# Turning gathered rows with SBUF moves and a VectorE block transpose in a routed-expert kernel

## What was changed

The seven TensorE transposes of a tile are gone. The gather lands in one of two slots; SyncE then issues four SBUF-to-SBUF moves, each taking a quarter of the columns (224) of all 128 partitions into 32 partitions of one of two other slots. One VectorE instruction transposes 32 x 32 blocks of that slot into the two PSUM banks that TensorE wrote before. The column order that results is interleaved by seven, so the fold reads its weights with a stride of seven numbers. ScalarE now makes the rounded part of the last two chunks and the copy of the seventh, which VectorE made before. VectorE takes the hidden copy ahead of the turned tile. GpSimd's loop is written out, reads its indices in place, and runs four tiles ahead instead of eight.

```diff
+RUN = KC * 32
+SLOT = 2
+QUART = 4
-LAG = 8
+LAG = 4
...
-        src_now = sb("src_now", [128, RING], U32)
-        dst_now = sb("dst_now", [128, RING], U32)
...
-        N_FILLED = 13
+        N_FILLED = 12
...
             for b in range(B):
                 sp.dma_start(columns_of[:, b, 1:H + 1, :].rearrange("w h k -> h w k"), windows(b * H, H)).then_inc(hoods_stored, 16)
+
+            def move(t):
+                sp.wait_ge(gathered[t % SLOT], 16 * (t // SLOT + 1))
+                if t < SLOT:
+                    sp.wait_ge(fold_ready, E * J - 3 + 2 * t)
+                    sp.wait_ge(filled, N_FILLED - 1 + t)
+                else:
+                    sp.wait_ge(hood_turned, t - 1)
+                for a in range(QUART):
+                    sp.dma_start(hoods_sb[a * 32:(a + 1) * 32, SLOT + t % SLOT, :].rearrange("p (t k) -> p t k", k=RUN),
+                                 hoods_sb[:, t % SLOT, a * RUN:(a + 1) * RUN]).then_inc(moved[t % SLOT], 16)
+
+            for t in range(TILES):
+                move(t)
             sp.wait_ge(hood_turned, TILES)
...
-            def gather(t, s, n, free):
-                if free:
-                    pool.wait_ge(hood_turned, t - RING + 1)
-                pool.tensor_copy(src_now[:, s:s + 1], src_idx[:, bass.ds(t, 1)]).then_inc(index_now, 1)
-                pool.wait_ge(index_now, n)
-                pool.nop(nofuse=True)
-                pool.indirect_dma_start(hoods_sb[:, s, 0:ROW], None, hoods[:, :],
-                                        bass.IndirectOffsetOnAxis(ap=src_now[:, s:s + 1], axis=0)).then_inc(gathered[s], 16)
-
-            def scatter(t, s, n):
+            def gather(t):
+                if t >= SLOT:
+                    pool.wait_ge(moved[t % SLOT], 16 * QUART * (t // SLOT))
+                pool.indirect_dma_start(hoods_sb[:, t % SLOT, 0:ROW], None, hoods[:, :],
+                                        bass.IndirectOffsetOnAxis(ap=src_idx[:, t:t + 1], axis=0)).then_inc(gathered[t % SLOT], 16)
+
+            def scatter(t):
                 pool.wait_ge(res_copied, t + 1)
-                pool.tensor_copy(dst_now[:, s:s + 1], dst_idx[:, bass.ds(t, 1)]).then_inc(index_now, 1)
-                pool.wait_ge(index_now, n)
-                pool.nop(nofuse=True)
-                pool.indirect_dma_start(mixed[:, :], bass.IndirectOffsetOnAxis(ap=dst_now[:, s:s + 1], axis=0),
-                                        res[:, s, :], None).then_inc(scattered[s], 16)
+                pool.indirect_dma_start(mixed[:, :], bass.IndirectOffsetOnAxis(ap=dst_idx[:, t:t + 1], axis=0),
+                                        res[:, t % RING, :], None).then_inc(scattered[t % RING], 16)
             pool.wait_ge(index_ready, 1)
...
                     pool.wait_ge(fold_ready, E * J - 2)
                     pool.memset(hoods_sb[:, 1, ROW:ROW + 1], 1.0).then_inc(filled, 1)
-                if t == RING - 2:
-                    pool.wait_ge(fold_ready, E * J)
-                    pool.memset(hoods_sb[:, RING - 2:RING, ROW:ROW + 1], 1.0).then_inc(filled, 1)
-                gather(t, t % RING, t + 1, t >= RING)
-            with pool.Fori(0, ROUNDS // RINGS) as n:
-                i = n * RINGS
-                for s in range(RINGS * RING):
-                    gather(LAG + i * RING + s, s % RING, LAG + i * 2 * RING + 2 * s + 1, True)
-                    scatter(i * RING + s, s % RING, LAG + i * 2 * RING + 2 * s + 2)
-            n = LAG + ROUNDS * 2 * RING
-            for t in range(ROUNDS * RING, TILES):
+                gather(t)
+            for t in range(TILES):
                 if t + LAG < TILES:
-                    n += 1
-                    gather(t + LAG, t % RING, n, True)
-                n += 1
-                scatter(t, t % RING, n)
+                    gather(t + LAG)
+                scatter(t)
...
                     if not first or t >= 2:
                         act.wait_ge(hid_ready, t - 1)
-                    act.activation(hood_r[:, s % 2, 0:KA, :], ps[:, 2 * (s % 2), :].rearrange("p (k i) -> p k i", i=128),
-                                   ACT.Copy).then_inc(hood_high, 1)
+                    first_bank, last_bank = (ps[:, 2 * (s % 2) + n, :].rearrange("p (k i) -> p k i", i=128) for n in range(2))
+                    act.activation(hood_r[:, s % 2, 0:KA, :], first_bank, ACT.Copy).then_inc(hood_high, 1)
+                    act.activation(hood_t[:, s % 2, :, :], last_bank[:, NEXT:KC - KA, :], ACT.Copy)
+                    act.activation(hood_r[:, s % 2, KA:KS, :], last_bank[:, 0:NEXT, :], ACT.Copy).then_inc(hood_high, 1)
                 if not first or t >= 1:
                     act.wait_ge(hid_ready, t)
...
                     if whole_by_dve(n - 2):
                         pe.wait_ge(whole_copied, n - 1 - (E * J - WHOLE_DVE))
-                v = wef_pool[m % 2] if by_pool(s) else wef[:, m % 2, :]
+                v = (wef_pool[m % 2] if by_pool(s) else wef[:, m % 2, :]).rearrange("p (m k) -> p k m", k=KC)
                 for k in range(KC):
                     if k == KA and before is not None:
                         low(before)
                     a = 4 + 2 * (n % 2) + (k >= KA)
-                    last = pe.matmul(ps[:, a, (k % KA) * 128:(k % KA + 1) * 128], v[:, k * 128:(k + 1) * 128], ident,
+                    last = pe.matmul(ps[:, a, (k % KA) * 128:(k % KA + 1) * 128], v[:, k, :], ident,
                                      start=k % KA == 0, stop=k % KA == KA - 1 or k == KC - 1, is_transpose=True)
                 last.then_inc(fold_ready, 1)
...
-            def turn_hood(t, s, i, free):
-                pe.wait_ge(gathered[s], 16 * (i + 1))
-                if free:
-                    pe.wait_ge(hood_copied, t - 1)
-                for k in range(KC):
-                    a = 2 * (s % 2) + (k >= KA)
-                    last = pe.transpose(ps[:, a, (k % KA) * 128:(k % KA + 1) * 128], hoods_sb[:, s, k * 128:(k + 1) * 128], ident)
-                last.then_inc(hood_turned, 1)
-
             def turn_hid(t, s, free):
                 pe.wait_ge(gelu_ready, t + 1)
...
                 last.then_inc(res_ready, 1)
-            def tile(t, s, i, first=False, drain=False):
+            def tile(t, s, first=False, drain=False):
                 hidden_e = expert_of(t - 1) if (not first or t >= 1) and (not drain or t == TILES) else None
                 project_e = expert_of(t - 2) if not first or t >= 2 else None
-                if not drain:
-                    turn_hood(t, s, i, not first or t >= 2)
                 if not first or t >= 2:
                     turn_hid(t - 2, s - 2, not first or t >= 3)
...
                     pe.wait_ge(next_low, E - SPLIT_FIRST)
                     pe.wait_ge(next_low_pooled, SPLIT_FIRST)
-                tile(t, t % RING, t // RING, True)
+                tile(t, t % RING, True)
             with pe.Fori(0, ROUNDS // RINGS) as n:
                 i = n * RINGS + HEAD // RING
                 for s in range(RINGS * RING):
-                    tile(i * RING + s, s % RING, i + s // RING)
+                    tile(i * RING + s, s % RING)
             for t in range(HEAD + ROUNDS * RING, TILES + 2):
-                tile(t, t % RING, t // RING, drain=t >= TILES)
+                tile(t, t % RING, drain=t >= TILES)
...
                 if not first or t >= 2:
                     e = dve.value_load(expert[0:1, bass.ds(t - 2, 1)], min_val=0, max_val=E - 1)
-                if not drain:
-                    dve.wait_ge(hood_turned, t + 1)
-                    if not first or t >= 2:
-                        dve.wait_ge(hid_ready, t - 1)
-                    first_bank, last_bank = (ps[:, 2 * (s % 2) + n, :].rearrange("p (k i) -> p k i", i=128) for n in range(2))
-                    dve.tensor_copy(hood_r[:, s % 2, KA:KS, :], last_bank[:, 0:NEXT, :]).then_inc(hood_next, 1)
-                    dve.tensor_copy(hood_t[:, s % 2, :, :], last_bank[:, NEXT:KC - KA, :])
-                    dve.wait_ge(hood_next, t + 1)
-                    dve.tensor_tensor(hood_r[:, s % 2, KS + KA:2 * KS, :], last_bank[:, 0:NEXT, :], hood_r[:, s % 2, KA:KS, :], ALU.subtract)
-                    dve.wait_ge(hood_high, t + 1)
-                    dve.tensor_tensor(hood_r[:, s % 2, KS:KS + KA, :], first_bank, hood_r[:, s % 2, 0:KA, :],
-                                      ALU.subtract).then_inc(hood_copied, 1)
                 if not first or t >= 2:
                     dve.wait_ge(hid_turned, t - 1)
                     if not first or t >= 4:
                         dve.wait_ge(res_ready, t - 3)
                     dve.tensor_copy(hid_t[:, s % 2, :], ps[:, 6, 0:INNER]).then_inc(hid_copied, 1)
+                if not drain:
+                    dve.wait_ge(moved[s % SLOT], 16 * QUART * (i * (RING // SLOT) + s // SLOT + 1))
+                    turned = ps[:, 2 * (s % 2):2 * (s % 2) + 2, :].rearrange("p n r -> p (n r)")[:, 0:ROWP]
```

(15 more changed lines are left out.)

## What the kernel has to compute

```python
def _expert(x, g, b, W1, B1, DW, BDW, W2, B2):          # INNER = 384
    xn = (x - mean) / jnp.sqrt(var + EPS) * g + b       # over channels
    h = einsum('bchw,ic->bihw', xn, W1) + B1
    h = depthwise_conv_3x3(h, DW, padding='SAME') + BDW
    h = gelu(h, approximate=False)
    return einsum('bihw,ci->bchw', h, W2) + B2
vals, idx = top_k(softmax(logits), 2)
tw = vals / vals.sum(-1)
x = x + (tw * outs_of_the_two_chosen_experts).sum()     # x is group-normed on the way in
x = x + _L1_conv_ref(_gn(x), ...)                       # spectral layer
```

## The kernel as it stood

| | before |
|---|---|
| time, median of 3 | 617.22 us |
| profiled execution, time | 617.4 us |
| its span | 615.6 us |
| TensorE busy | 513.6 us (83%) |
| VectorE busy | 318.4 us (52%) |
| ScalarE busy | 166.1 us (27%) |
| GpSimd busy | 260.9 us (42%) |

### Its profile

How to read it: one execution, slowest core, us unless ns; L and a number is a source line. 1 busy time by engine, 2 the same in 40 slices (tenths; PEclk the granted TensorE clock), 3 DMA queues, 4 the chain that set the end, 5 groups by cost and what they waited for, 6 DMA issues and landing times.

```text
span 615.6 us, 11356 instructions
## 1 busy us (share of the span) xinstructions
PE 513.6 (83%) x3201; PEld 467.2 (76%) x3202; DVE 318.4 (52%) x746; ACT 166.1 (27%) x333; POOL 260.9 (42%) x400
## 2 busy tenths in 40 slices
PE   0767655799999999999999999999999991467674
PEld 0656543699999999999999999999999981264542
DVE  3898999633443344433444344433444332965744
ACT  1156655221122211221122121221122212304255
POOL 0323634524434444434444444434434327963430
PEclk9978888699999999999999999999999995679879
DMA  8409400523222222222222332232322136100003
GB/s 228 139 19 198 96 1 1 175 91 98 88 77 97 98 94 81 84 97 97 87 78 93 97 94 78 87 97 89 99 75 92 43 87 225 82 1 1 0 0 103
DMA packets 17358, 53.30 MB, mean 87 GB/s; under 512 B 3844, under 2 KB 8580, under 8 KB 17110
## 3 DMA queue, kind: packets, MB, share of 16 engines
q0 software_dynamic: 7952, 35.23, 18.0%
q1 hardware_dynamic: 8644, 17.70, 10.4%
q10 hardware_dynamic: 738, 0.05, 0.1%
HBM read 42.84 MB, written 10.13 MB: 86 GB/s over the span
## 4 chain that ended last, share of the span: by engine, by line
PE 71%; DVE 18%; DMA 4%; issue 3%; ACT 2%; POOL 1%; ACTq 0%; DVEq 0%; SPq 0%; POOLq 0%
PE ps L845 56%; PE ps L973 9%; PE ps L981 4%; DVE arena L1320 2%; DMA lnb_sb<-in_ln_b 2%; DVE hood L1241 1%; DVE arena L1222 1%; DVE tile_e L1337 1%; DMA tail<-mixed 1%; DVE stats L1195 1%; DVE arena L1327 1%; PE ps L907 1%; DVE tvar L1254 1%; DMA hood<-hoods,src_now 1%; PE ps L1162 1%
## 5 line engine op out<-in xcount | busy, mean ns | idle before, releaser
L845 PE MATMUL ps<-wt_parts,hood_parts 128*128 x852 | 166.4, 344 | 0.0
L845 PEld LDWEIGHTS ps<-wt_parts,hood_parts 128*128 128x128 f32 x852 | 145.7, 190 | 0.0
L1424 DVE TENSOR_TENSOR loop_sb<-ps,b_sb 128x96 f32<-128x96 f32 x71 | 18.3, 258 | 184.6 <-PE ps L845 184.6
L735 ACT ACTIVATE loop_sb<-ps 128x384 f32<-128x384 f32 x71 | 34.9, 491 | 249.9 <-PE ps L845 249.9
L557 POOL DMA_INDIRECT mixed<-loop_sb,dst_now x71 | 70.7, 996 | 58.2 <-POOL dst_now L554 54.9
L549 POOL DMA_INDIRECT hood<-hoods,src_now x71 | 70.8, 997 | 54.0 <-POOL src_now L546 54.0
L973 PE MATMUL ps<-k_sb,hood 128*128 128x128 f32 x497 | 67.7, 277 | 9.2 <-POOL hood L568 7.2
L845 PEld LDWEIGHTS ps<-w_sb,loop_sb 128*128 128x128 f32 x426 | 58.6, 191 | 20.0 <-issue 1.3
L845 PE MATMUL ps<-wt_high,hood_parts 128*128 x284 | 72.3, 336 | 0.0
L973 PEld LDWEIGHTS ps<-k_sb,hood 128*128 128x128 f32 x497 | 57.6, 147 | 10.7 <-issue 9.4
L546 POOL COPY src_now<-src_idx 128x1 uint32 (+1 forms) x71 | 15.0, 211 | 113.6 <-PE ps L973 106.8
(11 more groups left out here) (242 smaller groups left out, 676.9 us busy)
## 6 DMA issues: line engine op xcount, KB each, us to landing
hoods<-turn SPq DMA_DIRECT2D x4, 1164.0 KB, 17.1
tail<-mixed SPq DMA_DIRECT2D x8, 384.0 KB, 6.1
arena<-in_x SPq DMA_DIRECT2D x4, 384.0 KB, 6.5
w_sb<-in_w SPq DMA_DIRECT2D x1, 1152.0 KB, 16.1
hood<-in_x SPq DMA_DIRECT2D x1, 1152.0 KB, 6.9
out<-hood SPq DMA_DIRECT2D x6, 192.0 KB, 2.1
hood<-hoods,src_now POOLq DMA_INDIRECT x71, 3.9
mixed<-loop_sb,dst_now POOLq DMA_INDIRECT x71, 2.3
```

What stands on the lines that cost most here:

```text
L735: act.activation(hid[:, (s - 1) % 2, :], ps[:, 4 + (s - 1) % 2, 0:INNER], ACT.Gelu).then_inc(gelu_ready, 1)
L845: return pe.matmul(o, lhsT, rhs, start=first, stop=last, **more)
L1424: dve.tensor_tensor(res[:, (s - 2) % RING, :], ps[:, 7, 0:C], b2_sb[:, bass.ds(e, 1), :].rearrange("p a c -> p (a c)"), ALU.add).then_inc( ...
```

## On the chip

The kernel now needs 5.8% more time.

| | before | after |
|---|---|---|
| time, median | 617.25 us (616.32 to 619.65) | 654.60 us (652.01 to 655.76) |
| ratio, 95% interval | | 1.0576 [1.0549, 1.0602] |
| span of the profiled execution | 615.6 us | 650.2 us |
| TensorE busy, 200 to 480 us | 278.8 of 280 us | 237.4 of 280 us |
| VectorE busy, 200 to 480 us | 114.6 us | 168.5 us |

The account below looks back on a forecast made before the run. The prediction took TensorE to bound the loop over 71 gathered tiles. From 617 us it took 54 for the transposes and added 3 for the start, 2 for strided fold reads and 2 for stalls: 570 us, range 560 to 602.

Parts of the forecast that it names:

- TensorE bounds the loop, and the seven transposes are on its path.: Loop over 71 gathered tiles: the chain of waits is TensorE alone, 5.50 us a tile, seven row transposes taking 0.76 us.
- Without them the tile falls from 5.50 to 4.74 us, 54 us in all.: Gathered-tile loop: removing seven TensorE transposes saves 0.76 us on each of 71 tiles, if nothing else takes over.
- Gather, move, next gather is one cycle per two tiles; it takes 8.2 us against 9.5, so it fits.: Two landing slots: gather lands after 3.9 us, four moves take some 4 us; with hand-over about 8.2 us.
- Contention can eat the slack, and I allow 2 us of stalls.: Loop transfers: moves double the bytes, contention may use up the cycle's slack; 2 us added to the kernel's time.
- The DMA share goes to perhaps 0.65.: DMA engines in the loop: doubled bytes raise their busy share from 0.2 to 0.3 to perhaps 0.65.
- The block transpose takes about 1.1 us.: VectorE in the loop: block transpose of 896 columns, estimated from copies at about 1.1 us, fitting within 4.74 us.
- The start costs about 3 us more, and the strided weight reads in the fold perhaps 2.: Before the loop: an added move and longer path to the first tile, about 3 us; strided fold reads, perhaps 2.
- The way to slower that was named: Loop moves sharing engines with the next gather take 8 us, cycle 12, tile 6.0, kernel about 653 us; slower 0.10.

## Review

### Why the prediction was wrong

The forecast was 570 us with a range of 560 to 602, and the kernel took 654.6 us, 5.8% more than before.

The main cause: in the changed kernel a landing slot is occupied by the gather, then by the issue and the transfer of four moves, and with two slots this cycle of 11.84 us serves only two tiles, 5.92 us a tile, against 5.48 before. With four landing slots (gathers six tiles ahead, and W2 of one expert for all to make room) the kernel took 592.7 us at 5.00 us a tile; with the same edits but two slots it took 663.5 us at 6.04 us a tile. The loss adds up: against TensorE's own 4.95 us the cycle cost 0.97 us a tile, 68 us; the transposes that went away brought 0.53 us a tile, 37 us; the start took 3.7 us more. That is 35 us, and the profiled spans differ by 34.6.

- **"TensorE bounds the loop, and the seven transposes are on its path."** Right. Once the slots were out of the way it came back as the limit: 275.5 of 280 us busy with four slots, with VectorE close behind.
- **"Without them the tile falls from 5.50 to 4.74 us, 54 us in all."** Mis-sized. In the first tiles of the changed kernel, where nothing else held it up, TensorE needed 4.95 us. The three hidden transposes took 0.49 us once they followed matmuls, against 0.33 behind the other seven, and the matmuls 4.46 against 4.41. The removal is worth about 0.53 us a tile against the measured pace of 5.48, 37 us. The durations of this pipelined chain could not be subtracted group by group.
- **"Gather, move, next gather is one cycle per two tiles; it takes 8.2 us against 9.5, so it fits."** This is the step that failed. The cycle was the right thing to look at, but the sum was 3.6 us short, in two terms. The gather was taken at 3.9 us from the kernel before, where the loop's only other transfers were the small scatters; beside the moves it took a median of 5.03. With the moves cut to 32-byte pieces it took 4.1 again. The four moves were taken at 4 us and took 6.5: the issues of 0.35 to 0.43 us became 0.55 to 0.60, so that three of them with their gaps took 1.9 us, and the fourth took 4.64 us from its issue to its landing, where the estimate rested on a 192 KB store that landed in 2.1. The hand-overs took 0.3 us, as assumed. Together 11.8 us.
- **"Contention can eat the slack, and I allow 2 us of stalls."** This treated as a small correction what decides the case. Once the cycle is longer than two of TensorE's tiles, every microsecond of it costs half a microsecond on each of 71 tiles. The slack against the true floor was 2 x 4.95 - 8.2 = 1.7 us, and the transfers overran their sum by 3.6. The 2 us set aside for stalls in the whole kernel stand against 68 us.
- **"The DMA share goes to perhaps 0.65."** It was 0.58, and 0.68 with four slots: the slower kernel has the lower share. A share that leaves four tenths idle didn't say whether a chain of dependent transfers is quick enough. The Trainium skill, "DMA: Bandwidth & Descriptors", section "Anatomy of one DMA — SWDGE (gpsimd) path", gives a transfer on GpSimd's path a fixed part of about 2.0 us that doesn't depend on its size. No run here isolates it for a gather. A move goes through SyncE's queue, another path; with 32-byte pieces the first tile's last move landed 1.79 us after its issue.
- **"The block transpose takes about 1.1 us."** Mis-sized as the kernel has it: 1.87 us. With contiguous columns on both sides it took 1.13 us, so the strides of 7 and 4 numbers add 0.75 us. The Trainium skill, "SBUF — State Buffer", section "Door 1: The DMA port swizzle (why `[64,N]` ≈ `[32,N]`)", says that an access that crosses to a new 16-byte line of SBUF pays a penalty. A step of 7 float32 numbers is 28 bytes, and this case's two times agree, though they don't tell the input's stride from the output's. It wasn't the cause: the kernel with the faster transpose took 657.2 us.
- **"The start costs about 3 us more, and the strided weight reads in the fold perhaps 2."** The first is right: the first result came 3.7 us later. The second was not seen: the fold's last transposes started at 101.8 us against 102.4 before, and the first gather at 105.3 against 106.3, although most of these weight loads took 0.22 us instead of 0.14 (medians).
- **The way to slower that was named** (moves of 8 us, a cycle of 12 us, 653 us, inside a chance of 0.10) was the mechanism that happened, with other parts: the moves took 6.5 us and the gather 1.1 us more. Its chance was set far too low for a cycle estimated at 86% of its limit out of two durations, neither measured beside the other.

What stays open in part is why the last move takes 4.6 us in the loop. Its bytes explain about 1 us (3.6 us with 32-byte pieces), and a quarter of the pieces changed nothing (4.6 us). At the start, with little in flight, it took 3.2 us with all its bytes and 1.8 us with few. The traces also record each packet of a transfer, and these records point to the timing of the two streams. With two slots, the landing of one slot's move releases the next gather into that slot, a median of 0.9 us after the other slot's moves began to be issued, so gather and moves run together in every tile, and the last packet of the moves ended 3.9 us after the fourth issue. With four slots the gathers were issued 1.4 us before and 3.5 us after the first issue, and the last packet ended after 2.3 us, with the same bytes and the same pieces (medians of tiles 15 to 59). This points to the gather that runs at the same moment, but no run moved it alone. How much of the 4.6 us is waiting behind the other slot's gather and how much behind the three moves ahead of it was not separated.

### What to carry to other kernels

When a buffer's life gets a second transfer, write down the whole cycle of that buffer (gather, hand-over, issues, move, hand-over) and divide it by the number of buffers. Compare that, and not the busy share of the DMA engines, with the pace of the bounding engine. Take the durations from a stretch in which all these transfers run together. If there is none, take the sum for a lower bound: here the gather came out 1.1 us over its estimate and the four moves 2.5 us. Here two more buffers turned a loss of 6% into a gain of 4%. Their room came from keeping one expert's W2 for all, which gives a wrong result; whether a correct kernel has the room was not tried.

### What the runs showed of the hardware

- A 128 x 896 float32 block transpose on VectorE from SBUF to PSUM took 1.13 us with contiguous columns and 1.87 us with steps of 7 numbers read and 4 written.
- A SyncE issue of a 128-piece move took 0.60 us, and 0.59 us with a quarter of the pieces, where the issues near the end of the kernel before took 0.35 and 0.43 us; four in a row are a serial 2.4 us on that queue.
- Cutting a move from 896-byte to 32-byte pieces took its last landing in the loop only from 4.6 to 3.6 us, but brought the gather beside it from 5.0 to 4.1 us.
- The same moves ended sooner at a higher busy share of the DMA engines: the last packet 2.3 us after the fourth issue at 0.68, against 3.9 us at 0.58, when the gathers no longer started together with them.
- A 128 x 128 float32 weight load for a transpose took a median of 0.22 us with a step of 7 numbers and 0.14 us with contiguous ones.
